# A fused token, attention and expert kernel on one core: six load DMAs per expert, the bias bl brought in by an owners' matmul, and a reordered start of the expert blocks

## The chip, the cores and the metric

The kernel runs on one core of one Trainium2 chip. The metric is the device time of one execution in microseconds (us). PE is TensorE, DVE VectorE, ACT ScalarE, POOL GpSimd and SP SyncE; SPq, ACTq and so on are the engines' own instruction queues. PSUM has eight banks, called bank[0] to bank[7].

## The reference

Images (2 x 3 x 64 x 64) become 256 tokens each, 32 text tokens are appended, one linear attention layer with an MLP follows, and then a mixture of experts, which takes the second half of the time:

```python
h = tokens of the image, joined with txt                        # (2, 288, 192)
h = h + attention_block(layernorm(h))
xt = layernorm(h).reshape(-1, 192)                              # 576 tokens
scores = softmax(xt @ gate_w.T); topk_w, topk_idx = top_k(scores, 2); topk_w = topk_w / sum
for each of the 32 experts e:
    a = gelu(xt @ W1[e] + b1[e])                                # 192 -> 512
    a = gelu(a @ W2[e] + b2[e])                                 # 512 -> 512
    z = a @ W3[e] + b3[e]                                       # 512 -> 64
    y[e] = z @ Wl[e] + bl[e]                                    # 64 -> 192
h = h + sum over the token's two experts of topk_w * y[expert]
```

The biases are not zero in the inputs that are used, and all of it is float32. An expert's weights are 0.39 MB (W1), 1.05 MB (W2), 0.13 MB (W3) and 0.05 MB (Wl), 1.62 MB in all; bl is 192 numbers.

## The kernel before, in words

**Routing.** A token's row goes to each of its two experts. Rows are sorted by expert and padded to groups of 32 (a lane); four lanes make a superblock (block for short here) of 128 rows, so one block may hold up to four experts. With these inputs there are 54 lanes and 14 blocks. The number of blocks and the experts' places are only known at run time. DVE works them out (L799 to L840) and raises `s_sched`.

**Loads.** SP loads weights in the order of the experts. The first ten loads are fixed, the next 22 take the expert's number from a table `load_of`, which SP reads into registers two loads at a time (`next_pair`, L347), three numbers each: the expert, and two counts, `spent` and `spent_2`, of copies that must have been made before ring slots are free. Each number is followed by a check of its bounds. A load is seven DMAs (`load_expert`, L307 to L315): W1 in three, W2, W3, Wl and bl. W1 and W2 go to a ring of ten slots, W3 and Wl (with bl as a 65th row below the 64 of Wl) to a second ring of eleven. `tell_loaded` (L344) waits until load k - 1 has landed and raises `s_kl`; it runs after load k has been issued and, at every second load, after the next pair has been read.

**Blocks.** Weights are copied from the rings, at slots read into registers, into four work buffers, one lane each: W1 by ACT (L1139), W2 by DVE (three lanes, L878) and ACT (the fourth, L1146, L1151), W3 by DVE (L891), Wl by POOL (L515). PE runs `to_next_block` in a loop, two blocks interleaved: W1 of the next block (L1533 adds b1, L1539 and L1542 are the products), the turning of both hidden layers (L1550), W3 of this one (L1584), b2 and W2 of the next (L1574, L1568) in two halves, the turning of z (L1590), Wl of this one (L1600). b1 and b2 come in by a matmul of `own` (which expert owns a lane, one-hot, three times since the float32 biases are split into three bf16 parts `eb_bf`) with `eb_bf`; bl comes in by a row of ones in `bzT` against the 65th row of Wl. POOL splits the biases (L482 to L487) between two groups of its rstd operations (L453) of the last layer norm.

**Start of the blocks.** The input rows of blocks 1 and 2 are not read back from memory but gathered by PE (`gather_block`, L1516) with one-hot matrices that DVE builds (`find_slots`, L846 and L849). DVE's order is written by hand: one-hots of block 1, the softmax sums `tw` (L854 to L860), reads of the block count, W2 copies of block 1, one-hots of block 2, the copy of b3, h1, ring slots, W3 copies, answer tables for both of a token's experts (L923 to L937), W2 copies of block 2, the answer numbers (L944 to L948), and then a loop over blocks. The answer tables say to which answer row a result row is scattered; PE sums them (L1623). PE's order: W1 of block 1, turning of h1, gather of block 2, b2 and W2 of block 1, the sums of both tables, the loop. After the last block the answers are read back, weighted and stored.

Of the kernel before, what the change touches and what calls it, by code (L numbers as in the profile page):

```python
# [16 lines left out]
EMB = 64  # L17
# [17 lines left out]
LOAD_DMAS = 7  # L35
# [16 lines left out]
B3_AT, B1_AT, BIASES = EHID, EHID + BOT, EHID + BOT + EHID  # L52
NUMBER, ACTIVE, SPENT, SPENT_2 = range(4)
X2_SP = 4
NQ = 42
# [27 lines left out]
def fusion_kernel(nc, a, out):  # L83
# [6 lines left out]
    with ExitStack() as ctx:  # L90
# [85 lines left out]
        qkv_w = before_blocks("qkv_w", [DH + 1, 2, 3 * D]); proj_w = before_blocks("proj_w", [DH + 1, 2, D])  # L176
        eb_rest = qkv_w[0:3 * E, :, :].rearrange("p k n -> p (k n)")[:, 0:BIASES]
# [4 lines left out]
        sc = routing("sc", [TC, NC, E + 2]); sm = sb("sm", [TC, NC]); top = routing("top", [TC, NC, 8])  # L182
# [12 lines left out]
        number_of = sb("number_of", [1, TC], I32); slot_of = sb("slot_of", [1, 2, TC + LANES], I32); load_of = sb("load_of", [1, E + 1, 3], I32); total = sb("total", [1, 3], I32);   # L195
# [7 lines left out]
        work_wl = work[0:BOT + 1, LANES * (EXPERT_N + WL_AT):LANES * (EXPERT_N + EXPERT_N2)].rearrange("p (j f) -> p j f", j=LANES)  # L203
# [4 lines left out]
        bzT = sb("bzT", [BOT + 1, SLOTS]); by = sb("by", [SLOTS, D])  # L208
        bh1 = sb("bh1", [SLOTS, 4, 128]); bh2 = norm_room[:, 0:EHID].rearrange("s (k p) -> s k p", k=4)
        bh1T, bh2T = (an_room[:, i * EHID:(i + 1) * EHID].rearrange("p (k s) -> p k s", k=4) for i in range(2))  # L210
        eb_bf = sb("eb_bf", [3 * E, BIASES], BF16); own = sb("own", [3 * E, LANES, GROUP], BF16)
# [85 lines left out]
        def load_expert(sp, e, s, s2, loaded, before_second):  # L297
# [17 lines left out]
            sp.dma_start(into_2(BOT, BOT + 1, WL_AT, D), at("L0_ffn_bl").unsqueeze(1)).then_inc(loaded, 16)  # L315
# [5 lines left out]
        def _(sp):  # L321
# [24 lines left out]
            def next_pair(k):  # L346
                _, found = nc.values_load_multi_w_load_instructions(  # L347
                    load_of[0:1, k:k + 2, :].rearrange("p o t -> p (o t)"), [mybir.EngineType.SP], min_val=0, max_val=E - 1)
                return found[0:3], found[3:6]
# [11 lines left out]
            pair = next_pair(EARLY)  # L361
            for k in range(EARLY, E):
                expert, spent, spent_2 = pair[(k - EARLY) % 2]
# [25 lines left out]
        def _(pool):  # L389
# [72 lines left out]
            link(pool.memset(bzT[BOT:BOT + 1, :], 1.0))  # L462
# [18 lines left out]
            pool.wait_ge(s_bl, 16 * 9)  # L481
# [25 lines left out]
            def fetch_wl(b1, at):  # L507
# [5 lines left out]
                pool.nop(nofuse=True)  # L513
                for j in range(LANES):
                    ins = pool.tensor_copy(work_wl[:, j, :],  # L515
                                           ring_2[0:BOT + 1, bass.ds(found[j], 1), WL_AT:WL_AT + D].rearrange("p o f -> p (o f)"))
# [20 lines left out]
            nb = blocks(pool)  # L537
            pool.wait_ge(s_xt, 2)
            pool.wait_ge(s_slot2, 1)
            fetch_wl(1, 0)  # L540
            spread_owners(2, LANES)
# [26 lines left out]
        def _(dve):  # L568
# [261 lines left out]
            dve.tensor_scalar(load_of[0:1, :, 0], bank[6][0:1, ACTIVE * TC:ACTIVE * TC + E + 1], float(E - 1), None, ALU.min)  # L830
            for t in (SPENT, SPENT_2):
                last = dve.tensor_scalar(load_of[0:1, :, t - 1], bank[6][0:1, t * TC:t * TC + E + 1], float(2 * LANES - 1), None, ALU.add)
# [394 lines left out]
        def _(pe):  # L1227
# [443 lines left out]
```

## Time and profile before

| | us |
|---|---|
| median of 3 runs | 301.29 (300.11 to 302.39) |
| profiled execution, its own time | 300.7 |
| its span | 299.0 |
| busy PE / DVE / ACT / POOL | 245.5 / 189.7 / 144.7 / 120.5 |
| DMA | 62.15 MB, mean 208 GB/s over the span |

The span runs from the first to the last instruction of the profile; 1.7 us of the execution's own time lie around it. The routing ends near 121 us; the blocks run from there to 285, and the last 14 us read, weight and store the answers. A wait is named by the engine and line that ended it. PEclk is the granted TensorE clock, 1.00 for 2.4 GHz and 0.50 for 1.2 GHz; in a window it is a mean of the two.

### The profile page before, as it was taken

The page shows a single profiled execution, that of the slowest core. Times are in us where ns is not written, and L with a number is a line of the kernel's source. Part 1 is how long each engine was busy: PE and PEld are TensorE (multiplying, and loading weights), DVE is VectorE, ACT ScalarE, POOL GpSimd, SP SyncE. Part 2 cuts the span into 40 slices and gives each one's busy share as a digit, 9 for nine tenths or more (in the row PEclk, how much of TensorE's full clock was granted, in tenths as well). Part 3 has the DMA queues.
Part 4 walks back from the last instruction along what each step waited for, and adds up shares of the span by engine and source line. Part 5 has one row for each costly group of instructions (what it writes and reads, how often), then busy time and mean ns, then how long its engine had stood idle before and what let it go on. Part 6 is the DMA issues. An engine that isn't in the chain of part 4 may idle for free.

```text
span 299.0 us, 7862 instructions
## 1 busy us (share of the span) xinstructions
PE 245.5 (82%) x2184; PEld 146.9 (49%) x2184; DVE 189.7 (63%) x558; ACT 144.7 (48%) x302; POOL 120.5 (40%) x218
## 2 busy tenths in 40 slices
PE   1898999997999955939969999999998399499700
PEld 1866777665888844817324334444433144144200
DVE  5799617776245178765957787778774447538306
ACT  2557711434232222470356787877770845575100
POOL 8999204101067930770204433555353015314310
PEclk9999999997599995885979999999999789879965
DMA  2254506999969800218586997988899688790025
GB/s 25 15 117 102 166 2 209 340 350 344 321 207 370 299 1 2 59 50 279 187 290 225 346 305 252 308 284 316 277 280 337 235 279 271 266 347 30 15 64 140
DMA packets 35669, 62.15 MB, mean 208 GB/s; under 512 B 9920, under 2 KB 26480, under 8 KB 31552
## 3 DMA queue, kind: packets, MB, share of 16 engines
q1 hardware_dynamic: 30240, 55.06, 56.1%
q0 software_dynamic: 2912, 5.14, 6.2%
q10 hardware_dynamic: 2496, 1.72, 1.9%
q8 instruction: 7, 0.11, 0.2%
q14 instruction: 14, 0.11, 0.1%
HBM read 57.23 MB, written 4.67 MB: 207 GB/s over the span
## 4 chain that ended last, share of the span: by engine, by line
PE 35%; SPq 25%; DVE 19%; issue 11%; DMA 3%; ACT 3%; DVEq 2%; POOL 1%; ACTq 0%; POOLq 0%
SPq L347 6%; SPq L309 5%; PE bank L1395 5%; PE bank L1568 4%; PE bank L1404 4%; DVE arena L613 3%; DVE arena L609 3%; SPq L314 3%; SPq L315 3%; SPq L311 3%; DVE arena L878 2%; SPq L313 2%; SPq L307 2%; PE bank L1235 2%; PE bank L1516 2%
## 5 line engine op out<-in xcount | busy, mean ns | idle before, releaser
L878 DVE COPY arena<-arena 128x1024 f32 x84 | 55.2, 726 | 10.1 <-SPq L344 6.6
L1139 ACT COPY arena<-arena 128x768 f32 x56 | 43.8, 833 | 24.9 <-SPq L344 16.9
L1568 PE MATMUL bank<-arena,an_room 128*32 128x512 f32 x448 | 55.6, 617 | 0.0
L515 POOL COPY arena<-ring 65x192 f32 x56 | 31.2, 595 | 58.0 <-PE bank L1600 44.9
L864 DVE COPY an_room<-bank 128x256 f32<-128x256 f32 x56 | 21.0, 419 | 20.4 <-PE bank L1550 18.6
L453 POOL TENSOR_TENSOR r<-var_e,minus_half 96x1 f32<-96x1 f32 (+2 forms) x12 | 7.7, 642 | 49.4 <-DVE var_e L627 46.6
L527 POOL DMA_INDIRECT expert_answers<-by,answer_no x14 | 13.7, 982 | 30.1 <-ACT by L1159 29.3
L1539 PE MATMUL bank<-arena,bxT 128*32 128x512 f32 x112 | 16.7, 669 | 11.0 <-ACT arena L1139 10.3
L1262 PE MATMUL bank<-arena 128*128 128x192 f32 x84 | 20.8, 381 | 4.4 <-ACT arena L1010 2.4
L1568 PEld LDWEIGHTS bank<-arena,an_room 128*32 128x32 f32 x448 | 12.2, 112 | 24.1 <-issue 22.5
L1262 PEld LDWEIGHTS bank<-arena 128*128 128x128 f32 x84 | 15.3, 215 | 8.4 <-ACT arena L1010 3.0
L1146 ACT COPY arena<-arena 128x1024 f32 x14 | 14.6, 1044 | 7.0 <-PE bank L1568 7.0
L499 POOL DMA_INDIRECT expert_rows<-norm_room,dest x12 | 11.7, 971 | 13.0 <-DVE dest L823 9.7
L891 DVE COPY arena<-ring 128x256 f32 x56 | 14.8, 325 | 3.1 <-PE bank L1516 3.1
L1135 ACT ACTIVATE norm_room<-bank 128x256 f32<-128x256 f32 x28 | 9.2, 380 | 15.5 <-PE bank L1568 15.5
L1542 PE MATMUL bank<-arena,bxT 128*32 128x256 f32 x224 | 16.5, 415 | 0.0
L1128 ACT ACTIVATE bh<-bank 128x256 f32<-128x256 f32 x28 | 9.2, 382 | 11.8 <-PE bank L1542 11.8
L1151 ACT COPY arena<-arena 128x1024 f32 x14 | 14.6, 1046 | 0.0
L1395 PE MATMUL bank<-arena 96*128 96x288 f32 x48 | 14.6, 455 | 0.0
L1542 PEld LDWEIGHTS bank<-arena,bxT 128*32 128x32 f32 x224 | 8.2, 120 | 12.4 <-issue 10.4
L903 DVE TENSOR_TENSOR bzT<-bank,b_of 64x128 f32<-64x128 f32 x14 | 4.0, 283 | 16.2 <-PE bank L1590 16.2
L1584 PE MATMUL bank<-arena,an_room 128*32 128x64 f32 x448 | 10.8, 230 | 3.6 <-DVE an_room L864 3.6
(302 smaller groups left out, 477.9 us busy)
## 6 DMA issues: line engine op xcount, KB each, us to landing
arena<-in_L_ffn_W_dram SPq DMA_DIRECT2D x32, 1024.0 KB
arena<-in_L_ffn_W_dram SPq DMA_DIRECT2D x32, 256.0 KB
arena<-in_L_ffn_W_dram SPq DMA_DIRECT2D x64, 64.0 KB
ring<-in_L_ffn_W_dram SPq DMA_DIRECT2D x32, 128.0 KB
expert_rows<-arena SPq DMA_DIRECT2D x1, 1920.0 KB, 8.3
ring<-in_L_ffn_Wl_dram SPq DMA_DIRECT2D x32, 48.0 KB
bx<-expert_rows ACTq DMA_DIRECT2D x13, 96.0 KB, 5.1
arena<-in_L_attn_fc_w_dram POOLq DMA_DIRECT2D x2, 576.0 KB, 5.5
```

Of the source, the lines that this page charges most:

```text
L309: sp.dma_start(into(g * EMB, (g + 1) * EMB, W1_AT + EHID, HALF), at("L0_ffn_W1")[:, 128:D, g * HALF:(g + 1) * HALF].rearrange("o p h -> p ...
L347: _, found = nc.values_load_multi_w_load_instructions(load_of[0:1, k:k + 2, :].rearrange("p o t -> p (o t)"), [mybir.EngineType.SP], min_v ...
L515: ins = pool.tensor_copy(work_wl[:, j, :], ring_2[0:BOT + 1, bass.ds(found[j], 1), WL_AT:WL_AT + D].rearrange("p o f -> p (o f)"))
L864: dve.tensor_copy(dst[:, 2 * g:2 * g + 2, :], src[:, g * 2 * SLOTS:(g + 1) * 2 * SLOTS].rearrange("p (k s) -> p k s", k=2)).then_inc(done[ ...
L878: return dve.tensor_copy(work_w2[:, j, 2 * g:2 * g + 2, :].rearrange("p k f -> p (k f)"), ring[:, bass.ds(found[j], 1), W2_AT + g * 1024:W ...
L891: ins = dve.tensor_copy(work_w3[:, j, :, :].rearrange("p k f -> p (k f)"), ring_2[:, bass.ds(found[j], 1), W3_AT:W3_AT + 4 * BOT].rearrang ...
L1139: return act.copy(work_w1[:, j, :], ring[:, bass.ds(found[j], 1), W1_AT:W2_AT].rearrange("p o f -> p (o f)"))
L1262: ins = pe.matmul(bank[6 + i % 2][:, kk * D:(kk + 1) * D], hot[:, g % 2, (k + kk) * 128:(k + kk + 1) * 128], rows, start=True, stop=True)
L1395: ins = pe.matmul(bank[4 * b + f % 2][:, 0:NTOK], fc1_w[:, k, f * 128:(f + 1) * 128], xT[0:DH, k, b * NTOK:(b + 1) * NTOK], start=(k == 0) ...
L1539: pe.matmul(bank[0][lane(j), :], bxT[:, 0, lane(j)], work_w1[:, j, 0:EHID], start=False, stop=False)
L1542: ins = pe.matmul(bank[0][lane(j), g * HALF:(g + 1) * HALF], bxT[:, 1 + g, lane(j)], work_w1[:, j, EHID:], start=False, stop=(g == 1))
L1568: ins = pe.matmul(bank[1][lane(j), :], bh1T[:, k, lane(j)], work_w2[:, j, k, :], start=False, stop=(k == 3))
```

## The change

- **Six DMAs.** bl is no longer loaded with each expert. All 32 bl are loaded at the start, three times, as 192 more columns of `eb` (1280 instead of 1088), and split with the other biases. A second owners' tile `own_l` is copied by POOL in `fetch_wl`, and `wl_block` opens with a bf16 matmul of `own_l` with bl's columns of `eb_bf`; the four products with Wl (64 rows instead of 65) add to it.
- **SP.** The expert's number is read without a check; the two counts keep theirs. `tell_loaded(k - 1)` now comes before the next numbers are read.
- **Block 2's gather.** `find_slots(1)` directly follows `find_slots(0)`. PE gathers the first 128 columns between W1 of block 1 and the turning of h1, the other 64 after it. POOL sets block 2's owners before it waits for the gather.
- **DVE's start.** h1 of block 1 is copied between the two halves of its W2 copies. The answer tables are split: the first before the W2 copies of block 2, the second in block 1's turn of `to_next_block`, whose first iteration is now written out before the loop, on PE with the sum of the second table after W3. The softmax sums move behind the answer numbers, and the reads of the block count to just before the loop. W3 of block 2 is copied there too and W2 of block 3 follows it.
- `sc`, the tile of the softmax, moves from the arena into a tile that it shares with `by`.

```diff
-LOAD_DMAS = 7
+LOAD_DMAS, LOADS = 6, 2
...
-            sp.dma_start(into_2(BOT, BOT + 1, WL_AT, D), at("L0_ffn_bl").unsqueeze(1)).then_inc(loaded, 16)
...
                 load_expert(sp, expert, k % WBUF, k % WBUF_2, s_ld[k % 2], wl_copied)
-                if (k - EARLY) % 2 == 1 and k + 1 < E:
-                    pair = next_pair(k + 1)
                 if k > EARLY:
                     tell_loaded(k - 1)
+                if (k - EARLY) % LOADS == LOADS - 1 and k + 1 < E:
+                    found = next_loads(k + 1)
...
-                pool.dma_start(eb[i * E:(i + 1) * E, B1_AT:], a["L0_ffn_b1"]).then_inc(s_bl, 16)
+                pool.dma_start(eb[i * E:(i + 1) * E, B1_AT:BL_AT], a["L0_ffn_b1"]).then_inc(s_bl, 16)
+                pool.dma_start(eb[i * E:(i + 1) * E, BL_AT:], a["L0_ffn_bl"]).then_inc(s_bl, 16)
...
+                pool.tensor_copy(own_l[:, :, :], owner_T[:, bass.ds(at, LANES)].unsqueeze(2).to_broadcast([3 * E, LANES, GROUP]))
...
+                pe.matmul(bank[6][:, 0:D], own_l[:, :, :].rearrange("p j s -> p (j s)"), eb_bf[:, BL_AT:], start=True, stop=False)
                 for j in range(LANES):
-                    ins = pe.matmul(bank[6][lane(j), 0:D], bzT[:, lane(j)], work_wl[:, j, :], start=True, stop=True)
+                    ins = pe.matmul(bank[6][lane(j), 0:D], bzT[:, lane(j)], work_wl[:, j, :], start=False, stop=True)
...
             w1_block(1)
+            gather_columns(1, 0, bank[7])
             turn_hidden(1, bh1, s_h1, bank[2], s_t1)
-            gather_block(1, bank[7])
+            gather_columns(1, 1, bank[7]).then_inc(s_xt, 1)
...
+            pe.wait_ge(s_xc, 2)
+            sum_answers(0)
+            to_next_block(1, 2, lambda: sum_answers(1))
+            with pe.Fori(2, nb) as b1:
+                to_next_block(b1, pe.snap(b1 + 1), lambda: None)
```

On SP, at the end of an odd load (W2, W3, Wl and bl are the DMAs named ffn_W and ffn_bl; a pair's numbers are `load_of`). Before:

```order
L311 DMA arena<-in_L_ffn_W_dram 128x2048
L313 DMA ring<-in_L_ffn_W_dram 128x256
L314 DMA ring<-in_L_ffn_Wl_dram 64x192
L315 DMA ring<-in_L_ffn_bl_dram 1x192
L347 TENSOR_LOAD load_of
L347 ISA x12
L307 ISA [waits even_expert_loaded,work_w2_second_half_by_dve,work_w2_second_half_by_act]
```

And now:

```order
L313 DMA arena<-in_L_ffn_W_dram 128x2048
L315 DMA ring<-in_L_ffn_W_dram 128x256
L316 DMA ring<-in_L_ffn_Wl_dram 64x192
L348 TENSOR_LOAD load_of [waits even_expert_loaded]
L351 ISA x2
L352 ISA x2
L309 ISA [waits work_w2_second_half_by_dve,work_w2_second_half_by_act]
```

The DMA of bl is gone, four checks stand behind the read instead of six (each is two of the twelve or eight ISA), and the wait for the landing of the even load has moved from the first instruction of the next load to the read itself.

On DVE, from the one-hots of block 1 (`arena<-arena,dest_f`) to the W3 copies (`arena<-ring`); 128x1024 are W2 copies, `an_room<-bank` the copies of h1. Before:

```order
L849 SCALAR_TENSOR_TENSOR arena<-arena,dest_f 96x128 x5
L854 TENSOR_REDUCE sm<-arena 96x6 [waits exp_done]
L276 TENSOR_LOAD total
L279 TENSOR_LOAD total
L262 TENSOR_LOAD slot_of
L878 COPY arena<-arena 128x1024
L849 SCALAR_TENSOR_TENSOR arena<-arena,dest_f 96x128 x5
L864 COPY an_room<-bank 128x256
L596 SCALAR_TENSOR_TENSOR slot_of<-an_room,bank 1x96 [waits vector_chain]
L262 TENSOR_LOAD slot_of [waits vector_chain,block_turned]
L891 COPY arena<-ring 128x256
```

And now:

```order
L853 SCALAR_TENSOR_TENSOR arena<-arena,dest_f 96x128 x5
L853 SCALAR_TENSOR_TENSOR arena<-arena,dest_f 96x128 x5
L264 TENSOR_LOAD slot_of
L875 COPY arena<-arena 128x1024
L861 COPY an_room<-bank 128x256
L875 COPY arena<-arena 128x1024
L600 SCALAR_TENSOR_TENSOR slot_of<-an_room,bank 1x96 [waits vector_chain]
L264 TENSOR_LOAD slot_of [waits vector_chain,block_turned]
L888 COPY arena<-ring 128x256
```

The one-hots of block 2 have moved ahead of all W2 copies, the softmax sums (sm) and the reads of `total` are gone from here, and h1 is copied before the second half of W2.

On PE, from the last W1 products of block 1 (32x256) to W1 of block 2; 128x128 from norm_room and 64x128 are the gather, 128x54 the sums of the answer tables, 32x64 is W3. Before:

```order
L1542 MATMUL bank<-arena,bxT 32x256 x8
L1550 MATMUL bank<-ident,bh 128x128
L1516 MATMUL bank<-arena,norm_room 128x128 [waits slots_onehot_ready] x6
L1516 MATMUL bank<-arena,norm_room 64x128 x6
L1574 MATMUL bank<-eb_bf,own 128x512 [waits block_owners_ready]
L1568 MATMUL bank<-arena,an_room 32x512 x7
L1568 MATMUL bank<-arena,an_room 32x512 x7
L1623 MATMUL bank<-an_room 128x54 [waits answers_placed,block_x_ready]
L1623 MATMUL bank<-norm_room 128x54 [waits answers_placed] x6
L1640 UNCONDITIONAL_BRANCH
L1533 MATMUL bank<-eb_bf,own 128x512 [waits block_owners_ready]
```

And now:

```order
L1558 MATMUL bank<-arena,bxT 32x256 x8
L1532 MATMUL bank<-arena,norm_room 128x128 [waits slots_onehot_ready] x6
L1566 MATMUL bank<-ident,bh 128x128
L1532 MATMUL bank<-arena,norm_room 64x128 x6
L1590 MATMUL bank<-eb_bf,own 128x512 [waits block_owners_ready]
L1584 MATMUL bank<-arena,an_room 32x512 x7
L1584 MATMUL bank<-arena,an_room 32x512 x7
L1642 MATMUL bank<-an_room 128x54 [waits answers_placed,block_x_ready]
L1549 MATMUL bank<-eb_bf,own 128x512 [waits block_owners_ready]
L1600 MATMUL bank<-arena,an_room 32x64 x7
L1642 MATMUL bank<-norm_room 128x54 [waits answers_placed]
L1590 MATMUL bank<-eb_bf,own 128x512 [waits block_owners_ready]
```

The gather has been cut in two around the turning of h1, and the sum of the second table stands behind W3 of block 1 instead of ahead of W1 of block 2.

## Rows read from the trace of the kernel before

**Rows 1.** The page, part 4: the chain of waits by engine and by line

```profile
PE 35%; SPq 25%; DVE 19%; issue 11%; DMA 3%; ACT 3%; DVEq 2%; POOL 1%; ACTq 0%; POOLq 0%
SPq L347 6%; SPq L309 5%; PE bank L1395 5%; PE bank L1568 4%; PE bank L1404 4%; DVE arena L613 3%; DVE arena L609 3%; SPq L314 3%; SPq L315 3%; SPq L311 3%; DVE arena L878 2%; SPq L313 2%; SPq L307 2%; PE bank L1235 2%; PE bank L1516 2%
```

**Rows 2.** Timeline of PE: start, busy us, line, tiles, count, idle before

```profile
134.76 5.68 PE L1516 MATMUL bank<-arena,norm_room 96*128 96x128 f32 x24 [4.30 <-DVE arena L849]
...
146.80 0.38 PE L1533 MATMUL bank<-eb_bf,own 96*128 96x512 bf16 x1
...
168.77 0.39 PE L1533 MATMUL bank<-eb_bf,own 96*128 96x512 bf16 x1
...
177.57 0.39 PE L1533 MATMUL bank<-eb_bf,own 96*128 96x512 bf16 x1
...
181.09 0.76 PE L1584 MATMUL bank<-arena,an_room 128*32 128x64 f32 x32
...
236.67 1.94 PE L1539 MATMUL bank<-arena,bxT 128*32 128x512 f32 x8 [5.96 <-ACT arena L1139]
...
261.22 1.93 PE L1539 MATMUL bank<-arena,bxT 128*32 128x512 f32 x8 [4.33 <-ACT arena L1139]
...
271.87 0.39 PE L1533 MATMUL bank<-eb_bf,own 96*128 96x512 bf16 x1
```

**Rows 3.** Windows: length, busy of PE PEld DVE ACT POOL, PEclk, DMA, GB/s

```profile
64.00:69.00 5.00, 4.43 (x22) 2.86 (x20) 3.44 (x14) 1.38 (x5) 0.65 (x1) 1.00 1.06 350
177.90:186.70 8.80, 8.80 (x113) 3.66 (x113) 6.92 (x17) 7.00 (x15) 3.98 (x8) 1.00 0.80 266
236.70:248.00 11.30, 11.26 (x109) 4.94 (x110) 4.89 (x14) 6.97 (x15) 1.49 (x3) 0.76 0.91 306
```

**Rows 4.** Waits between 163 and 262 us: who for whom, total us, times, longest

```profile
ACT arena L1139 <- SPq L344: 16.9, 3, 7.9
```

**Rows 5.** Timeline of DVE, start of the blocks and block 4

```profile
129.30 3.85 DVE L878 COPY arena<-arena 128x1024 f32 x6 [3.52 <-issue]
133.08 1.24 DVE L846 TENSOR_SCALAR arena<-arena,dest_f 96x128 f32<-96x128 f32 x6
...
152.68 1.42 DVE L864 COPY an_room<-bank 128x256 f32<-128x256 f32 x4 [1.74 <-issue]
...
175.94 4.00 DVE L878 COPY arena<-arena 128x1024 f32 x6
```

**Rows 6.** Timeline of SP's queue: DMA issues

```profile
143.64 0.34 SPq L313 DMA_DIRECT2D ring<-in_L_ffn_W_dram  x1
...
148.08 0.34 SPq L307 DMA_DIRECT2D arena<-in_L_ffn_W_dram  x1
...
160.56 0.34 SPq L307 DMA_DIRECT2D arena<-in_L_ffn_W_dram  x1
...
244.19 0.34 SPq L307 DMA_DIRECT2D arena<-in_L_ffn_W_dram  x1
```

**Rows 7.** The chain in order of time on SP: start, us, line

```profile
168.01 0.48 SPq L314
...
169.01 1.01 SPq L347
...
170.05 0.15 SPq L347
...
257.06 0.02 SPq L344
```

**Rows 8.** Line L262, reads of ring slots into registers, 120 to 180 us

```profile
L262 DVEq TENSOR_LOAD <-slot_of x10: 343/349/624, 127.5 to 178.7; - x10
```

**Rows 9.** Timeline of POOL at the split of the biases, and DVE behind it

```profile
96.19 1.09 POOL L482 CAST eb_bf<-arena 96x1088 bf16<-96x1088 f32 x1
...
105.44 0.55 POOL L453 TENSOR_TENSOR r<-var_e,minus_half 96x1 f32<-96x1 f32 x1
...
106.03 0.38 DVE L623 TENSOR_SCALAR norm_room<-h,mv,r 96x192 f32<-96x192 f32 x1 [0.28 <-POOL r L453]
```

More of the change, by code:

```diff
@@ L344, in tell_loaded, with next_loads @@
                 sp.nop(nofuse=True).then_inc(s_kl, 1)
[L346 removed]
+            def next_loads(k):
                 _, found = nc.values_load_multi_w_load_instructions(
[L348 to L349 removed]
+                    load_of[0:1, k:k + LOADS, :].rearrange("p o t -> p (o t)"), [mybir.EngineType.SP])
+                return [(nc.s_assert_within(found[3 * i], 0, E - 1, skip_runtime_bounds_check_because="an expert's number, worked out as a rank among all experts"),
+                         nc.s_assert_within(found[3 * i + 1], 0, E - 1),
+                         nc.s_assert_within(found[3 * i + 2], 0, E - 1)) for i in range(LOADS)]
             for k in range(EARLY):
@@ L908, in _ @@
             dve.nop(nofuse=True).then_inc(s_w2b, 1)
-            nb, most = blocks(dve), blocks_but(dve, 1)
             found = slots(mybir.EngineType.DVE, 0, 2 * LANES)
@@ L942, in _ @@
             dve.wait_ge(s_ans, 1)
+            copy_h2(1)
+            copy_h1(2)
+            dve.wait_ge(s_sc, 16 * 2 * NC)
+            find_answers(1)
+            found = slots(mybir.EngineType.DVE, 2 * LANES, LANES)
+            dve.wait_ge(s_ans, 2)
             summed = bank[7][:, 0:3 * NSB].rearrange("s (t n) -> s t n", t=3)
@@ L948, in _ @@
             dve.tensor_scalar(answer_of[:, :], answer_f[:, :], -1.0, None, ALU.mult).then_inc(s_ansc, 1)
-            with dve.Fori(0, nb - 2) as b:
+            copy_z(1)
+            dve.wait_ge(s_ex, 1)
+            link(dve.tensor_reduce(sm[:, :], sc[:, :, 0:E], AX_X, ALU.add))
+            link(dve.reciprocal(sm[:, :], sm[:, :]))
+            link(dve.tensor_tensor(tw[:, :, :], sc[:, :, E:], sm[:, :].unsqueeze(2).to_broadcast([TC, NC, 2]), ALU.mult))
+            link(dve.tensor_tensor(tws[:, :], tw[:, :, 0], tw[:, :, 1], ALU.add))
+            link(dve.tensor_scalar(tws[:, :], tws[:, :], 1e-20, None, ALU.add))
+            link(dve.reciprocal(tws[:, :], tws[:, :]))
+            dve.tensor_tensor(tw[:, :, :], tw[:, :, :], tws[:, :].unsqueeze(2).to_broadcast([TC, NC, 2]), ALU.mult)
+            fetch_w3(slots(mybir.EngineType.DVE, LANES, LANES, 1))
+            copy_zT(1, 0)
+            await_weights(dve, weights_number(dve, 2 * LANES))
+            fetch_w2(found, 2, 0, s_w2d)
+            fetch_w2(found, 2, 1, s_w2b)
+            nb, most = blocks(dve), blocks_but(dve, 1)
+            with dve.Fori(1, nb - 2) as b:
                 b1 = dve.snap(b + 1)
@@ L1532, in w1_block @@
                 pe.nop(nofuse=True)
-                pe.matmul(bank[0][:, :], own[:, :, :].rearrange("p j s -> p (j s)"), eb_bf[:, B1_AT:], start=True, stop=False)
+                pe.matmul(bank[0][:, :], own[:, :, :].rearrange("p j s -> p (j s)"), eb_bf[:, B1_AT:BL_AT], start=True, stop=False)
                 pe.wait_ge(s_w1c, b1)
@@ L1618, in _, with sum_answers, to_next_block @@
             w2_half(1, 1)
-            pe.wait_ge(s_xc, 2)
-            for i in range(2 * NC):
-                k, c = i // NC, i % NC
+            def sum_answers(k):
                 pe.wait_ge(s_at, k + 1)
-                ins = pe.matmul(bank[7][:, 0:3 * NSB], at_slot[k][:, c, :], of_token[k][:, c, :, :].rearrange("p w n -> p (w n)"),
-                                start=(i == 0), stop=(i == 2 * NC - 1))
-            ins.then_inc(s_ans, 1)
-            def to_next_block(b1, after):
+                for c in range(NC):
+                    ins = pe.matmul(bank[7][:, 0:3 * NSB], at_slot[k][:, c, :], of_token[k][:, c, :, :].rearrange("p w n -> p (w n)"),
+                                    start=(k == 0 and c == 0), stop=(k == 1 and c == NC - 1))
+                ins.then_inc(s_ans, 1)
+            def to_next_block(b1, after, between):
                 w1_block(after)
@@ L1633, in to_next_block @@
                 w3_block(b1)
+                between()
                 add_b2(after)
```

72 lines of the change are left out of this document (31 added, 41 removed).

## The prediction, made blind

> **What bounds the kernel now.** I read the page first. Its chain of waits gives PE 35% and SPq 25% of the span, with the loop's load DMAs (L309 to L315) and one line that is no DMA, L347, the read of the next pair's numbers into SP's registers [rows 1]. So weight loading is on the path, by what SP can issue. The timeline of PE shows where. The small matmul that opens a superblock (L1533) comes every 8.79 us in blocks 3 to 10 (blocks 4 and 5: 168.77 and 177.57), PE busy 8.80 of 8.80 us [rows 2, 3]: there PE is the bound. But block 11's W1 starts only at 236.67 after 5.96 us idle and block 13's at 261.22 after 4.33 us, both behind ACT's copy of W1, and ACT waited 16.9 us for L344, the line that tells that an expert has landed [rows 2, 4]. After the gap the granted clock is down (0.76 as a mean over block 11) and the block takes 11.3 us instead of 8.8 [rows 3]. From block 4 (168.77) to block 14 (271.87) are 103.1 us where ten periods of 8.79 are 87.9: **15.2 us are lost to late weights**.
>
> Second, the start. Block 2 opens at 146.80: its rows are gathered by PE only from 134.76, because DVE builds their one-hots after its W2 copies [rows 2, 5]. Block 3 opens at 159.98, one period ahead of block 4: a gap of 13.2 us instead of 8.79.
>
> **Part 1: SP.** The DMA of bl stands between the end of the Wl issue (168.01 + 0.48) and the register read at 169.01: 0.5 us [rows 7]. Two per pair: 1.0. The read is 1.01 us and then six checks of 0.15 us with 0.10 around each [rows 7]; two of the six go: 0.5. Seven pairs take from 160.56 to 244.19, 11.95 us each [rows 6]; after: 11.95 - 1.5 = 10.45, say 10.5. A second gain is in the order: an even load was told after its successor's issue and the read, at 257.06 for load 28, whose issue began at 244.19, 12.9 us [rows 6, 7]. Now the telling comes ahead of the read: two issues of 3.9 us, 7.8 us.
> By my count over the inputs, 30 loads have tokens (two experts past the first ten get none), block 11 needs load 24, block 13 load 28, block 14 load 29, and load 19 may only reuse its Wl slot once block 5's Wl is copied. Load 12 starts at 148.08 now, held by load 11's wait for the second ring at 143.64 [rows 6]. W3's copy comes 4 us earlier (part 2), so 11 no longer waits: load 10 at 135.4, 12 at 146.0, 28 at 230, told at 237.9. Load 19's ring wait may add 1.8: 239.7.
>
> **Part 2: the start of the blocks.** On the old time base first. DVE: both one-hot sets end at 127.1 (the first ends at 124.3; the second takes 2.9 us, of which its first six operations are 1.24), no softmax sums (1.5 us) and no two reads of the block count (1.6) in front, so W2's copies start near 128.2, not 129.30, ahead of which DVE idles 3.52 us in issue [rows 5]. PE: columns of gather 2 stand right behind W1 of block 1 (ends 129.1), two halves of 1.6 us (the whole took 5.68 now, at half the clock after 4.30 us idle [rows 2]; half of it at full clock is 1.4, with the clock down 2.8), with the turning of h1 between: rows gathered at 133.1 instead of 140.4. W2 of block 1 then needs DVE's second half: h1 copied at 132.2, second half at 134.1 (1.0 us later than now, the price of the copy put between, which holds load 10 back as much). PE ends W2 at 137.2 instead of 145.5. It then waits for the first answer table, which DVE has at 139.9 (W3 copies 1.5, slots and groups 1.5, table 1.35): block 2 opens at 140.2, **6.6 us sooner**.
> Block 2 has more DVE work in it than a later one: W2 copies to 143.7, h copies 145.1, second table 146.5, while PE has ended W3 at 145.1 and waits 1.4 us for it. Then answers 1.1, z 0.25, softmax sums 1.5, W3 1.5, zT: 151.4, which W2's second half on PE (151.3) just hides. Block 3 opens at 152.0 (159.98 before). DVE copies W2 for block 3 to 155.9 and then reads block counts (1.6) and enters the loop, whose entry cost 1.74 us of issue now [rows 5]. In the loop such reads run ahead of the engine: the last slot read begins at 178.7 while the copies run to 179.94 [rows 5, 8], so I hide 1.8 of the 3.3 us and leave 1.5. h2 of block 2 is half copied at 157.8; PE wants it some 3.6 us after an opening (181.09 after 177.57 [rows 2]), at 155.7: 2.1 us lost. Block 4 opens at 152.0 + 8.9 + 2.1 = 163.1 instead of 168.77: **5.7 us sooner**.
> The Trainium skill (TensorE: Matmul & The Clock Gate, Architectural detail) gives VectorE a queue of 8 instructions. Six queued copies of 0.65 us would by that cover all of the 3.3 us; the sum would be 1.5 us lower. The row shows a lead of about 1.8 us at the most, and I keep to it.
>
> **Part 3: the price of bl by owners.** The split of the biases on POOL runs over 1280 columns instead of 1088: six operations of 1.09, 2.25, 1.08, 1.09, 2.24, 1.08 us, 8.83 in all (six in a row from 96.19, the first of them in rows 9), times 192/1088: 1.56 us. Right behind it stands the rstd of token chunk 3 (105.44, no idle before it), for which DVE waits at 106.03 [rows 9]; DVE has 0.28 us of idle to give before the next sum. So 1.3 us later for everything behind, on the path. Three more DMAs on POOL's queue near 17 us move the later weight loads 1.5 us; they end at 31 and nobody waits for one. Per block PE gets one more bf16 matmul of 192 columns. One of 512 columns (L1533) is busy 0.39 us [rows 2]; 192 columns are between 0 and 0.39, and I take its share, 0.15. PE is the bound, so times ten: 1.5. POOL's copy of the owners (0.3) goes ahead of its Wl copies, hidden: POOL is busy 3.98 us of block 5's 8.80 [rows 3].
>
> **Sum.** Block 4 at 168.77 - 5.7 + 1.3 = 164.4. Ten periods of 8.94: block 14 at 253.8 if the weights keep up. Block 13 would open at 244.9, and from telling to opening took 4.2 us (257.06 to 261.22 [rows 2, 7]): load 28 must be told by 240.7, and I have 237.9 to 239.7. The margin is thin, so I put 0.9 us for late weights. From block 14 to the end is 27.1 us now and 0.2 more. Span: 253.8 + 0.9 + 27.3 = 282.0; the profiled execution was 300.7 for a span of 299.0, so 283.7. The runs' median is 301.29, 0.6 above it: I say 284.
>
> **Rivals.**
> (a) The DMA engines become the bound. In the saturated stretch they move 350 GB/s at share 1.06; in a steady block 266 GB/s at 0.80, and 0.91 in block 11 [rows 3]. At 10.5 us a pair, 3.24 MB and about 0.2 MB of rows and answers make 330 GB/s, close to that. Landings would lag and, since SP now waits for landing before it reads on, each lag lengthens the pair. At 11.4 us load 28 is told at 245: block 13 3.8 to 5 us late, plus a clock drop (block 11 took 11.3 instead of 8.8): 290. The Trainium skill (DMA: Bandwidth & Descriptors, Specifications) puts the HBM limit per core near 358 GB/s; the row agrees with it, and by it alone the pair's floor would be 9.6 us and (a) would not come. 266 / 0.80 from the row gives 333 GB/s, hardly more than the 330 wanted. 17%.
> (b) The start gains nothing: DVE, with the answer tables and softmax sums now strung through block 2 (about 4 us), makes PE idle, the granted clock drops as it did ahead of gather 2 [rows 2], and block 4 opens at 168.8 or later. 284 + 4.4 = 288. 15%.
> (c) Slower: the telling before the read makes SP wait for the landing at every second load. For block 13 to open no sooner than now, load 28 must be told at 257, which takes pairs of (257 - 7.8 - 146) / 8 = 12.9 us: 2.4 us of waiting in each. From there on it is slower, at 13.3 about 304. Against it: at 12.9 us a pair the engines would be less loaded than now, and 1.62 MB at 350 GB/s are 4.6 us a load. 3%.
> (d) The change doesn't do what it says: the numbers no longer checked might still cost, or load 11 still waits on the second ring. Each gives up 3 to 4 us at the weights: 286 to 288. Inside the range; 5%.
> (e) Gains and losses cancel to within 1%: 3%. The rest, 57%, is the forecast, with its own range 280 to 287.
>
> **Numbers.** A measurement of this kernel tells about 1% from no change. The bounds of unknown costs (the bl matmul -1.5 to +2.4, loads at the loop's entry -1.5 to +1.8, PE's clock in the start +3, weights 0 to +6, the start up to -3) give 279 to 291. Faster by over 1% (below 298.3): 0.94; within 1%: 0.03; slower: 0.03.
>
> **What would show it.** Right: L344 no longer ends ACT's or DVE's waits in blocks 11 and 13, the clock stays 1.00 from block 4 to 14, periods of 8.9, pairs on SP of 10.5, block 2 opens near 141.5 and block 4 near 164.4, DVE's rstd wait near 107 longer by 1.3. Wrong: PE idle behind W1 copies late in the run, SP waiting in L344, or PE idle over 3 us in block 2 or 3.

## The result, and the profile after

The changed kernel takes 291.58 us (median of 4 runs, 290.61 to 292.69), the kernel before 301.84 beside it (300.11 to 302.66): ratio 0.967 with a 95% interval of 0.961 to 0.973. It is faster by 10.3 us where 17 were forecast (284.0, range 279 to 291), and lies 0.6 us outside the range. The profiled execution took 292.69 us for a span of 291.0; a span of 282.0 was forecast.

The page's chain of waits after, against [rows 1]:

```profile
PE 52%; DVE 18%; POOL 11%; DMA 9%; issue 5%; ACT 2%; DVEq 1%; SPq 0%; ACTq 0%; POOLq 0%
```

SP's queue has gone from 25% to nothing, and DMA has come from 3% to 9% (3% of it the landing of Wl, the last DMA of a load): what is left of the waiting for weights is put down to landings, no longer to issuing. The timeline of PE tells how much is left (as in [rows 2]; L1549 opens a block, L1555 is W1, L1615 the new matmul of bl, L1642 the sum of an answer table):

```profile
130.06 1.60 PE L1532 MATMUL bank<-arena,norm_room 96*128 96x128 f32 x12
...
140.63 0.32 PE L1642 MATMUL bank<-an_room 96*128 96x54 bf16 x6 [3.19 <-DVE an_room L931]
140.79 0.38 PE L1549 MATMUL bank<-eb_bf,own 96*128 96x512 bf16 x1
...
147.32 0.33 PE L1642 MATMUL bank<-norm_room 96*128 96x54 bf16 x6 [1.63 <-DVE norm_room L931]
...
162.64 0.39 PE L1549 MATMUL bank<-eb_bf,own 96*128 96x512 bf16 x1
...
180.46 0.26 PE L1615 MATMUL bank<-eb_bf,own_l 96*128 96x192 bf16 x1
180.65 0.53 PE L1617 MATMUL bank<-arena,bzT 64*32 64x192 f32 x8
181.11 0.39 PE L1549 MATMUL bank<-eb_bf,own 96*128 96x512 bf16 x1
...
229.56 1.07 PE L1555 MATMUL bank<-arena,bxT 128*32 128x512 f32 x8 [1.91 <-ACT arena L1156]
...
242.79 1.93 PE L1555 MATMUL bank<-arena,bxT 128*32 128x512 f32 x8 [3.94 <-ACT arena L1156]
...
263.31 0.39 PE L1549 MATMUL bank<-eb_bf,own 96*128 96x512 bf16 x1
```

The gather of block 2 starts at 130.06 instead of 134.76, block 2 opens at 140.79 (146.80 before) and block 4 at 162.64 (168.77). Block 6 opens at 181.11 and block 11 at 227.26, a period of 9.23 where it was 8.79. W1 of blocks 11 and 12 still waits for ACT's copy, 1.91 and 3.94 us, and the clock is down behind the second wait, in a window over block 12 (columns as in [rows 3]):

```profile
171.90:181.10 9.20, 9.15 (x114) 3.63 (x110) 6.73 (x17) 6.96 (x15) 3.97 (x8) 1.00 0.89 305
242.80:254.10 11.30, 11.30 (x110) 4.92 (x110) 5.19 (x15) 7.61 (x15) 1.38 (x2) 0.76 0.91 292
```

Block 14 opens at 263.31 instead of 271.87: 8.56 us of gain, made of 6.13 at block 4, less ten periods that are 0.44 longer (4.4), plus the late weights. Those are 263.31 - 162.64 - 92.3 = 8.4 us, where they were 15.2; 6.8 of the 15.2 went, and 14.3 had been forecast to go. Of the 8.4, the two waits are 5.9 and the slow clock in block 12 is about 2.1 (it took 11.3 us where a block takes 9.2). The waits for the telling of a landing (L345 now), by ACT (between 163 and 262 us, against [rows 4]) and of SP itself (between 146 and 241, eight pairs of loads):

```profile
ACT arena L1156 <- SPq L345: 12.6, 3, 6.3
```

```profile
SPq L345 <- DMA ring<-in_L_ffn_Wl_dram: 11.2, 9, 2.3
```

The second row had no counterpart before. SP stands in front of the telling until the expert has landed, 1.4 us a pair, and only then reads the next numbers (one of the nine waits, of 1.1 us, was for an odd load). Which load a block waited for can be read off the times: load 24 is told at 225.4 and load 26 at 238.6, each 4.2 us ahead of the late W1 of blocks 11 and 12. Block 13, which needs load 28, opens at 254.09 and waits for nothing, load 28 having been told at 249.3. Loads 28 and 29 on SP's queue, against [rows 6]:

```profile
241.11 0.34 SPq L309 DMA_DIRECT2D arena<-in_L_ffn_W_dram  x1
...
244.19 0.49 SPq L316 DMA_DIRECT2D ring<-in_L_ffn_Wl_dram  x1
245.05 0.34 SPq L309 DMA_DIRECT2D arena<-in_L_ffn_W_dram  x1
...
248.08 0.48 SPq L316 DMA_DIRECT2D ring<-in_L_ffn_Wl_dram  x1
```

Load 28's issue starts at 241.11 and load 29's ends at 248.56; load 28 is told, and the numbers are read, only at 249.3:

```profile
L348 SPq TENSOR_LOAD <-load_of x1: 1535/1535/1535, 249.4 to 249.4; - x1
```

That is 8.2 us after the start of its issue. Over the even loads from 12 to 28 it is 7.9 to 11 us, 9.3 in the mean, against the 7.8 of two issues in the forecast. Load 12 starts at 146.42 and load 28 at 241.11: 11.84 us a pair, where before it was 12.0.

In the runs below the times of one kernel lie up to 3% apart. Two causes show in the profiled executions. Those of seven_loads and read_first_again have a granted clock of 1.00 between 69 and 84 us, where all others have 0.66, and reach the blocks 5 us sooner; and in some the clock falls behind PE's 3.2 us wait for the first answer table. I therefore compare block openings, pairs of loads and late weights, and the medians only beside them. "Late" is the way from block 4 to 14 less ten periods of the same run. It grows where PE is early or fast as well as where loads are slow, so it is read together with block 14.

| profiled execution | median, us | pair, us | block 1 | block 4 | period | block 14 | late |
|---|---|---|---|---|---|---|---|
| before | 301.8 | 12.0 | 126.21 | 168.77 | 8.79 | 271.87 | 15.2 |
| changed | 291.6 | 11.8 | 127.21 | 162.64 | 9.23 | 263.31 | 8.4 |
| read_first | 284.6 | 11.0 | 127.14 | 165.43 | 9.23 | 257.71 | 0 |
| before_tell_first | 297.2 | 12.1 | 126.25 | 168.82 | 8.79 | 266.12 | 9.4 |
| no_bl_matmul | 291.6 | 11.6 | 126.98 | 161.70 | 9.05 | 264.46 | 12.3 |
| seven_loads | 295.8 | 12.1 | 121.80 | 157.47 | 9.23 | 262.60 | 12.8 |
| start_alone | 298.8 | 12.2 | 126.03 | 161.69 | 8.91 | 270.51 | 19.7 |
| half_w2 | 286.3 | 10.2 | 126.95 | 161.84 | 9.11 | 252.98 | 0 |
| read_first_late_split | 285.9 | 10.9 | 126.96 | 163.31 | 9.23 | 255.59 | 0 |
| read_first_again | 286.0 | 11.2 | 121.89 | 160.18 | 9.23 | 253.28 | 0.8 |
| changed_again | 292.5 | 11.8 | 127.27 | 165.62 | 9.23 | 265.43 | 7.5 |
| split_late_again | 287.6 | 11.0 | 126.72 | 162.98 | 9.23 | 256.62 | 1.3 |

### The profile page after: what moved, and what is told of

It is laid out like the page before. It is cut to its first block, busy times and chain, and to the rows that moved or that the text cites. A ratio compares the mean times of both kernels' runs of the same rounds, so it can differ in the third digit from the quotient of the medians.

```text
span 291.0 us, 7785 instructions
## 1 busy us (share of the span) xinstructions
PE 242.4 (83%) x2198; PEld 142.5 (49%) x2198; DVE 188.8 (65%) x558; ACT 144.7 (50%) x302; POOL 127.7 (44%) x234
## 4 chain that ended last, share of the span: by engine, by line
PE 52%; DVE 18%; POOL 11%; DMA 9%; issue 5%; ACT 2%; DVEq 1%; SPq 0%; ACTq 0%; POOLq 0%
PE bank L1584 14%; PE bank L1566 4%; PE bank L1555 4%; PE bank L1558 3%; DVE arena L617 3%; DVE arena L613 3%; PE bank L1600 3%; POOL expert_rows L502 3%; DMA ring<-in_L_ffn_Wl_dram 3%; PE bank L1252 2%; DMA bx<-expert_rows 2%; PE bank L1372 2%; PE bank L1279 2%; PE bank L1617 2%; PE bank L1412 2%
## 5 line engine op out<-in xcount | busy, mean ns | idle before, releaser
L1584 PE MATMUL bank<-arena,an_room 128*32 128x512 f32 x448 | 53.7, 598 | 0.0
L861 DVE COPY an_room<-bank 128x256 f32<-128x256 f32 x56 | 20.2, 418 | 21.5 <-PE bank L1566 21.5
L517 POOL COPY own_l<-owner_T 96x128 bf16 (+1 forms) x14 | 5.8, 415 | 55.3 <-PE bank L1617 45.2
L519 POOL COPY arena<-ring 64x192 f32 x56 | 29.9, 571 | 0.0
L531 POOL DMA_INDIRECT expert_answers<-by_room,answer_no x14 | 13.8, 984 | 21.5 <-ACT by_room L1176 19.9
L1555 PE MATMUL bank<-arena,bxT 128*32 128x512 f32 x112 | 15.8, 636 | 6.4 <-ACT arena L1156 5.8
L502 POOL DMA_INDIRECT expert_rows<-norm_room,dest x12 | 12.3, 1029 | 13.0 <-DVE dest L827 9.7
L1558 PE MATMUL bank<-arena,bxT 128*32 128x256 f32 x224 | 15.6, 397 | 0.0
L613 DVE TENSOR_TENSOR arena<-bank,arena 128x384 f32<-128x384 f32 x21 | 11.7, 555 | 2.2 <-PE bank L1279 2.0
```

The costliest lines, as they stand in the source:

```text
L502: pool.indirect_dma_start(out=rows[:, :], out_offset=bass.IndirectOffsetOnAxis(ap=dest[:, c, k:k + 1], axis=0), in_=norm[:, c, :], in_offs ...
L519: ins = pool.tensor_copy(work_wl[:, j, :], ring_2[0:BOT, bass.ds(found[j], 1), WL_AT:WL_AT + D].rearrange("p o f -> p (o f)"))
L613: link(dve.tensor_tensor(tmp, bank[6 + i % 2][:, 0:384].rearrange("p (k f w) -> p k f w", k=2, w=w), lo_mask[l][:, q0:q0 + 2, :].unsqueeze ...
L861: dve.tensor_copy(dst[:, 2 * g:2 * g + 2, :], src[:, g * 2 * SLOTS:(g + 1) * 2 * SLOTS].rearrange("p (k s) -> p k s", k=2)).then_inc(done[ ...
L1555: pe.matmul(bank[0][lane(j), :], bxT[:, 0, lane(j)], work_w1[:, j, 0:EHID], start=False, stop=False)
L1558: ins = pe.matmul(bank[0][lane(j), g * HALF:(g + 1) * HALF], bxT[:, 1 + g, lane(j)], work_w1[:, j, EHID:], start=False, stop=(g == 1))
```

## The experiments

### Is it the order of telling and reading?

**read_first**: the changed kernel, the next numbers read ahead of the telling, as before the change.

```diff
-                if k > EARLY:
-                    tell_loaded(k - 1)
                 if (k - EARLY) % LOADS == LOADS - 1 and k + 1 < E:
                     found = next_loads(k + 1)
+                if k > EARLY:
+                    tell_loaded(k - 1)
```

> The changed kernel, but SP reads the next pair's numbers before it waits for the landing of the even load, as the kernel before did. Theory A (each pair is a chain: issue of the even load, its landing 8 to 11 us later, then the 2.3 us read, then the next issue): the read now runs beside the landing, pairs shrink from 11.8 to 10.5 to 11.0 us, load 28 is told near 242 instead of 249.3, and the time falls from 291.6 to 285 to 288. Theory B (the DMA engines are at their limit): pairs stay at 11.5 or more, each even load is told about 1 us later, and the time is 291 to 293.

Measured: 284.56 us (282.39 to 287.0) beside 300.04 for before, ratio 0.951 (0.938 to 0.963). No block from 4 on waits for weights. SP waits for landings 4.6 us from load 12 to 28 where it was 11.2, all of it for the odd load of the pair before and none for the even one, and the pair falls to 10.97. The time is a little below the 285 to 288 of theory A, the rest is as it said. The two waits in rows of this run, SP's between 144.7 and 232 and ACT's between 163 and 262 us:

```profile
SPq L345 <- DMA ring<-in_L_ffn_Wl_dram: 4.6, 5, 1.3
```

```profile
ACT arena L1156 <- SPq L345: 0.9, 1, 0.9
```

And the window from 146 to 241 us, first of the changed kernel, then of read_first (columns as in [rows 3]):

```profile
146.00:241.00 95.00, 88.38 (x1040) 34.77 (x1040) 68.90 (x169) 63.68 (x128) 39.44 (x77) 1.00 0.88 298
```

```profile
146.00:241.00 95.00, 92.63 (x1099) 36.48 (x1101) 71.15 (x176) 69.45 (x137) 37.74 (x76) 0.98 0.94 318
```

A load is told later after its issue than in the changed kernel (load 28: 232.45 to 243.25, 10.8 us instead of 8.2) and yet 6 us earlier on the clock. The chain over all loads decides, not one telling. The DMA engines run at a share of 0.94 and 318 GB/s where the changed kernel had 0.88 and 298: over the whole stretch they could give more, and were not its limit.

**before_tell_first**: the kernel before with the telling ahead of the read.

```diff
-                if (k - EARLY) % 2 == 1 and k + 1 < E:
-                    pair = next_pair(k + 1)
                 if k > EARLY:
                     tell_loaded(k - 1)
+                if (k - EARLY) % 2 == 1 and k + 1 < E:
+                    pair = next_pair(k + 1)
```

> The kernel before with one part of the change alone: the landing of the even load is awaited and told before the next pair's numbers are read. Theory A: the pair's length stays near 12 us or grows to 12.5 (issues 8.8, wait for landing about 0.5 to 1, read 2.8), but load 28 is told 2 to 3 us sooner, so 299 to 302 against 301.8. If the order alone were worth most of the change, it would come to 293 to 296. Theory B: pairs 12 us, told 3 us sooner, 298 to 300.

Measured: 297.23 us (295.04 to 298.23) beside 300.04, ratio 0.995 (0.985 to 1.004): no difference that can be told, though the median lies below both of my ranges. In its profile the pair is 12.1 against 12.0, as long as before, load 28 is told at 253.5 instead of 257.06, and the late weights are 9.4 against 15.2. The same exchange of two steps that costs about 5 us in the changed kernel costs nothing here and may gain a little. My reading: with seven DMAs the two issues take longer (8.4 to 9.0 us, where the changed kernel has 7.4 to 8.8), so that less of the landing is left to wait for. The trace fits it: between the last issue of an even load's successor and the telling SP loses 1.5 us once (load 16, issues end at 180.74, told at 182.2) and 0.2 us once, 1.7 in eight pairs instead of 11.2. seven_loads below shows the same from the other side.

### What is the landing made of?

**half_w2**: the changed kernel; of W2 only half is loaded (0.52 of an expert's 1.62 MB left out) and copied twice.

```diff
-sp.dma_start(into(0, 128, W2_AT, 4 * EHID), at("L0_ffn_W2").rearrange("o (p k) h -> p o (k h)", k=4))
+sp.dma_start(into(0, 128, W2_AT, 2 * EHID), at("L0_ffn_W2").rearrange("o (p k) h -> p o (k h)", k=4)[:, :, 0:2 * EHID])
```

> The changed kernel, in which only the first half of each W2 is loaded (the same six DMAs, the W2 one with half its bytes) and copied twice: 0.52 MB of an expert's 1.62 are left out, all instructions stay. The telling still comes ahead of the read. Theory A1 (the 8 to 11 us from an even load's first issue to its landing are transfer, shared with the load issued behind it): it lands in 5.5 to 7.5 us, SP waits for nothing when it tells, pairs take 10.0 to 10.6 us and no block waits for weights: 284 or a little below. Theory A2 (most of the 8 to 11 us are fixed, the way of a DMA through its queue whatever its size): it lands after 7.5 us or more, pairs stay above 11.3, and a block still waits for ACT's W1: 288 to 291.

Measured: 286.3 us (282.67 to 287.03) against 301.34 for before, no interval; the profiled execution 282.67. The median lies between the two forecasts, the profile decides. SP's wait from load 12 to 28, and loads 28 and 29:

```profile
SPq L345 <- DMA ring<-in_L_ffn_Wl_dram: 0.6, 1, 0.6
```

```profile
226.56 0.34 SPq L309 DMA_DIRECT2D arena<-in_L_ffn_W_dram  x1
...
230.53 0.34 SPq L309 DMA_DIRECT2D arena<-in_L_ffn_W_dram  x1
...
236.77 0.34 SPq L309 DMA_DIRECT2D arena<-in_L_ffn_W_dram  x1
```

Load 28 is told at 234.1, 7.5 us after its start: the two issues and nothing more. The even loads from 12 to 28 are told 7.5 to 8.1 us after their start, and for one alone (load 16, 8.0 us) SP had to wait, so the others had landed by the end of the issues. The pair is 10.24 us and block 14 opens at 252.98; 10.5 and 253.8 were my numbers. So the forecast priced SP's instructions rightly and took landings as free. A1 holds but for that one load: with a third of the bytes gone landings are sooner, so they are transfer in large part. The 1.6 us a pair between 11.84 and 10.24 is the 1.4 us that SP stood waiting, nearly all.

### What is the start worth, and what the six DMAs?

**start_alone**: before, with the reordered start only. Of its edits against the changed kernel the fence shows three; the 65th row of Wl and of `bzT`, the six checks, the read ahead of the telling and the split of 1088 columns are put back too.

```diff
-LOAD_DMAS, LOADS = 6, 2
+LOAD_DMAS, LOADS = 7, 2
...
+            sp.dma_start(into_2(BOT, BOT + 1, WL_AT, D), at("L0_ffn_bl").unsqueeze(1)).then_inc(loaded, 16)
...
-                pe.matmul(bank[6][:, 0:D], own_l[:, :, :].rearrange("p j s -> p (j s)"), eb_bf[:, BL_AT:], start=True, stop=False)
```

> The kernel before with only the reordered start: bl comes by the seventh DMA into a 65th row of Wl again, no owners' matmul for it, six checks behind a read, and the numbers read ahead of the telling; what stays is the order of block 2's gather, DVE's start, and the split answer tables. What the start alone is worth. If its gain at block 4 (6 us in the profile of the changed kernel, 7 without the longer bias split) is kept to the end, where the weights are late anyway, depends on SP: theory A (SP's loads, at 12 us a pair, fix the late blocks): block 4 opens at 161.5 to 162, periods of 8.8 us, but load 28 is told at 252 to 256, so blocks 11 and 13 wait 4 to 7 us for ACT's W1 copies and about 3 to 4 of the 7 us are kept: 295 to 297.5, ratio 0.98 to 0.99. Theory B (the start's gain goes through whole): 293, ratio 0.975. The period tells as well whether all of the 0.44 us by which a period has grown is the bl matmul's and its surroundings': then it is 8.80 here; if the start's order has a share in it, it is above 8.9.

Measured: 298.76 us (293.34 to 300.35) beside 301.34, no interval, above the 295 to 297.5 of theory A. Theory A, and more than I gave it: block 4 opens 7.1 us sooner and block 14 only 1.4.

```profile
235.39 1.94 PE L1553 MATMUL bank<-arena,bxT 128*32 128x512 f32 x8 [10.93 <-ACT arena L1154]
...
259.39 1.93 PE L1553 MATMUL bank<-arena,bxT 128*32 128x512 f32 x8 [3.57 <-ACT arena L1154]
...
270.51 0.39 PE L1547 MATMUL bank<-eb_bf,own 96*128 96x512 bf16 x1
```

Block 11 is early, load 24 is told at 231.2 (232.5 before) whatever PE does, and the 7 us turn into waiting. The part of the change that looks largest in the profile is worth a fifth of its size until the loads are faster.

**seven_loads**: the changed kernel with the DMA of bl put back (its row is not used).

```diff
-LOAD_DMAS, LOADS = 6, 2
+LOAD_DMAS, LOADS = 7, 2
...
+            sp.dma_start(into_2(BOT, BOT + 1, WL_AT, D), at("L0_ffn_bl").unsqueeze(1)).then_inc(loaded, 16)
```

> The changed kernel with the seventh DMA, bl's, put back into every expert's load (its row is not used). Theory A: the issue of the even load's landing chain is hardly longer, since the landing of the even load is awaited anyway: pairs grow by 0.3 to 0.6 us of the 1.0 us issued, time +2 to +4 (293.5 to 295.5). If SP's issue were the bound: pairs +1.0, +7 to +8 us (299). Theory B (DMA engines): no more than +0.5 us in all.

Measured: 295.79 us (291.93 to 297.59), ratio 0.983 (0.967 to 0.999), where the changed kernel has 0.967 (0.961 to 0.973): slower by the medians, though the intervals overlap. The pair grows by only 0.3 us (12.1), less than two DMAs of 0.5: they fill time in which SP would have waited for the landing. Its waits between load 12 and load 28 (141 to 238 us; its telling is L346) are down from 11.2 us:

```profile
SPq L346 <- DMA ring<-in_L_ffn_bl_dram: 3.3, 3, 1.7
```

Late weights are 12.8 instead of 8.4.

**no_bl_matmul**: the changed kernel without the owners' matmul; bl is left out of the result.

```diff
-                pe.matmul(bank[6][:, 0:D], own_l[:, :, :].rearrange("p j s -> p (j s)"), eb_bf[:, BL_AT:], start=True, stop=False)
...
-                    ins = pe.matmul(bank[6][lane(j), 0:D], bzT[:, lane(j)], work_wl[:, j, :], start=False, stop=True)
+                    ins = pe.matmul(bank[6][lane(j), 0:D], bzT[:, lane(j)], work_wl[:, j, :], start=True, stop=True)
```

> The changed kernel without the matmul of the owners with bl (bl is left out of the output). Blocks now come every 9.24 us where PE is the bound. If the matmul is the whole price: 8.79 to 8.85 us; if only its own 0.19 us: 9.05. Theory A and B both say that the late weights set the end, so the time hardly moves: 290.5 to 291.6. If PE's blocks set the end after all: 4 us less, 287.5.

Measured: 291.64 us (289.86 to 293.7) beside 300.04, ratio 0.977 (0.966 to 0.988). The median is the changed kernel's, and the intervals overlap. The period falls to 9.05, 0.18 less, but the late weights are 12.3 instead of 8.4 and block 14 opens no sooner: a saving on PE is worth nothing either, as long as loads set the pace. The matmul explains 0.18 of the 0.44 by which the period grew. start_alone, which has no such matmul, has 8.91, and its 0.12 lies in front of W3 (from the last turning to W3 it is 0.73 us where before has 0.62). In half_w2 that stretch is 0.62 again. So 0.12 goes with something other than the matmul that is gone with half of W2. It is not the traffic alone: from 163 to 222 us start_alone moves 287 GB/s and before 295. Of the remaining 0.14, 0.12 lie ahead of the Wl products (here 1.86 us from W2's second half to them, 1.74 before, 1.75 in start_alone). No run isolates a cause of either, and both stay open.

### A version that beats both

**read_first_late_split** and, beside it, **read_first_again**. In the first, POOL splits the 192 columns of bl behind its last rstd and its iota.

```diff
+            split_biases(eb[:, :], eb_bf[:, 0:BL_AT], eb_rest[:, 0:BL_AT]).then_inc(s_eb, 1)
...
             pool.iota(slot_row[:, :], [[1, 2 * SLOTS]], base=SLOTS, channel_multiplier=0,
+            split_biases(eb_l[:, :], eb_bf[:, BL_AT:], eb_rest[:, BL_AT:]).then_inc(s_ebl, 1)
```

> read_first, and POOL splits only b1, b2 and b3 ahead of the rstd of token chunk 3; bl, in a tile of its own, is split behind POOL's last rstd operations and its iota, where POOL idles until the blocks. If the 1.0 us by which block 1 opened late in the changed kernel is the longer split's, it opens 0.7 to 1.0 us sooner than in read_first_again and the time falls by as much: about 283.5 where that is 284.5. If it is something else (three more DMAs on POOL's queue, the bigger tile), both are equal.

> read_first once more, beside its variant and in more rounds: ratio to before 0.950, 283 to 285.5, pairs near 11.0 us, periods of 9.2 us and no block from 4 on that waits for weights.

Measured: 285.9 (281.36 to 289.79) and 285.97 us (282.55 to 287.41), before 301.34. Between the two no difference can be told by the times. Both medians lie just above what was expected, and read_first_again has one late block after all, block 13, by 0.8 us. In the profiles the way from the split's first operation to block 1's opening is 126.21 - 96.19 = 30.02 us before, 127.21 - 96.16 = 31.05 in the changed kernel, and 126.96 - 96.60 = 30.36 with the late split: 0.7 of the 1.0 us come back. All twelve profiled executions bear this out: the way is 30.01 to 30.03 us in the three kernels that split 1088 columns and no bl at all, 31.02 to 31.05 in the seven that split 1280 at once, and 30.35 and 30.36 in the two with the late split. The 0.3 us that stay have no cause shown. The opening itself is no sooner, since that execution reached the split 0.44 us later.

Last, both kernels on one chip, in six executions each:

> The changed kernel itself, on the same chip and beside the same runs of before as split_late_again, so that the two can be set against each other. Ratio to before 0.967 as in its first measurement, 290 to 292.5, SP's pairs near 11.8 us, and blocks 11 to 13 late by some 8 us in all.

> read_first_late_split once more. If its gain over the changed kernel is real, it is 5 to 7 us below changed_again (the 8 us of late weights less what they leave in the start, and 0.7 us of the bias split): ratio to before 0.945 to 0.95. If the two are within 2 us, the order of read and telling was worth less than one profile of it showed.

Measured: changed_again 292.54 us (290.2 to 294.88), split_late_again 287.6 (284.76 to 290.27), before 301.25. The gain is 4.9 us, just below the 5 to 7 that were expected, and the two sets of six overlap at one value only. The order of the two steps and the late split are both in it; by the profiles the split's part is at most the 0.7 us above. Late weights 7.5 against 1.3. Its ratio to before is 287.6 / 301.25 = 0.955. Two profiles of the changed kernel show what sets its executions apart: the stretch of block 2, changed_again first, then the first profile.

```profile
141.00:156.00 15.00, 13.37 (x119) 4.90 (x117) 10.97 (x35) 6.98 (x14) 0.29 (x1) 0.70 0.97 327
```

```profile
141.00:156.00 15.00, 12.48 (x150) 5.55 (x150) 13.15 (x38) 8.90 (x19) 3.28 (x6) 1.00 0.92 312
```

In both PE had waited 3.2 us for the first answer table at 140.7. In one the granted clock then fell to 1.2 GHz for part of block 2 and block 4 opened at 165.62, in the other it stayed at 2.4 GHz and block 4 opened at 162.64. Of those 3.0 us 2.1 are left at block 14 (265.43 against 263.31; the two executions took 294.88 and 292.69). Where no block waits for weights they count in full: read_first, with a granted clock of 0.71 in this window, is 2.12 us behind read_first_late_split, which has 0.90, at block 4 (165.43 against 163.31) and 2.12 at block 14.

## Why the prediction was wrong, by its steps

**Part 1, the step that failed.** "Now the telling comes ahead of the read: two issues of 3.9 us, 7.8 us." The issues take that (241.11 to 248.56 for two is 7.45), but a load has landed only 7.9 to 11 us after its start. The sum put the wait for it at nothing. The change made telling and reading one chain: landing, then the read, then the next issue. The pair is 11.84 us and not 10.5, load 28 is told at 249.3 and not at 237.9 to 239.7, and late weights are 8.4 us and not 0.9, more than even the bounds gave them (0 to +6). With fewer bytes (half_w2) the same instructions give 7.5 and 10.24 us; with the read in front (read_first) the lateness is gone. The count of what goes (1.0 us of DMAs, 0.5 of checks) was sound, and so was load 12's start (146.0, measured 146.42). The margin was set on block 13 and load 28; the blocks that waited were 11 and 12, on loads 24 and 26. The only price of a landing in the prediction is the 4.6 us a load in rival (c), and it stands there as a reason against waiting. In the 12.9 us from issue to telling of the trace before I saw only two issues and a read; that the landing might have taken most of them was not to be read there, and I should have asked for the time of a landing before placing a wait on it.

**Part 2, right in place, too small in size.** Block 2 opens at 140.79 (my 140.2 + 1.3 = 141.5), block 3 at 152.77 (153.3), block 4 at 162.64 (164.4). The wait for the second table is 1.63 us (1.4 forecast), that for the first 3.19 (2.7). The 1.5 us that I charged for DVE's reads at the loop's entry did not come:

```profile
152.19 4.24 DVE L875 COPY arena<-arena 128x1024 f32 x6 [0.31 <-issue]
156.46 1.42 DVE L861 COPY an_room<-bank 128x256 f32<-128x256 f32 x4
```

The copy of h2 follows the last copy of W2 with nothing between, though the reads of the block count and the loop's entry lie there in DVE's stream: the two reads start at 153.0 and 153.6, beside the copies, which end at 156.43. The Trainium skill (TensorE: Matmul & The Clock Gate, Architectural detail) gives VectorE a queue of 8 instructions, and by my estimate from it all would be hidden. The trace agrees, and the lead of 1.8 us that I read off [rows 5, 8] was no bound.

**Part 3, mis-sized.** The longer split cost 1.0 us, not 1.3; 0.7 of it can be moved away. The matmul has 0.19 us of its own, at 0.15 forecast, but the period grew by 0.44: 2.9 us more over ten blocks than forecast. The 0.26 a block without a known cause are more than the matmul.

**The sum.** Forecast for block 14 was 253.8 + 0.9 = 254.7. With -1.8 from the start, +2.9 from ten periods of 9.23 for 8.94, and +7.5 from late weights it is 263.3, and 263.31 was measured. The end after it took 27.7 us, not 27.3.

**Rivals.** (a), at 17%, had the mechanism and nearly the time: "since SP now waits for landing before it reads on, each lag lengthens the pair", 290 us. Its reason, engines at their limit, does not hold as an average (share 0.88 here, 0.94 in read_first with a shorter pair). (b) is seen as a clock drop of some executions, not as a lost start. (c) asked for 2.4 us of waiting in each pair; it was 1.4. (d) did not come: the unchecked number costs nothing, and load 11 did not wait.

## What to carry to other kernels

A wait for a landing should not stand ahead of work that the next issue needs: read the next numbers first, then wait. A queue that issues one load after another passes each wait on to all later loads; here 1.4 us a pair became late blocks with six DMAs a load, while with seven the same order cost nothing that could be measured. A saving on an engine that is waited for only now and then (the start here, 7 us) is worth what the slowest chain behind it lets through, so ask first which chain that is. And shortening an issue can uncover a transfer that it hid.

## What the runs showed of the hardware

A 1.62 MB expert, sent as six DMAs with the next expert's right behind, lands 7.9 to 11 us after its first issue; with 1.10 MB it has landed after 7.5 to 8.1. That is well over the 4.6 us that 1.62 MB take at 350 GB/s. It shares the engines with the load behind it and with rows and answers, which would account for it, though no run takes these away. Over a short stretch (162.6 to 171.9 us) the changed kernel has share 1.03 and 357 GB/s although the mean from 146 to 241 is 298; a mean over pairs hides that. The Trainium skill (DMA: Bandwidth & Descriptors, Specifications) puts a core's HBM limit near 358 GB/s. This window agrees, but the page of the changed kernel has two slices of 7.3 us with more (columns 9 and 10, during the loads before the routing):

```profile
GB/s 26 15 118 93 196 3 147 327 374 373 357 113 334 296 186 0 23 54 96 317 308 283 320 318 289 238 334 310 305 275 284 299 327 240 293 282 184 4 77 132
```

Here 374 is measured, 4% above the figure, so it was no hard limit for this kernel. The other thing that the runs show is the clock behind PE's wait for the first answer table: after the same 3.2 us of idle PE, the granted clock of the next 15 us was 1.00 in one profile of the changed kernel and 0.70 in the other.
